# ScalarE copies the mask before it saves the second lot's lower halves

## What was changed

In ScalarE's list for a step the byte copy of the mask now stands ahead of the copies of lot 1's lower halves, which before were made at the end of the step before. The copies of lot 0 and of the values for the next step still follow, and the slots of other work still come last.

```diff
             def keep_pay(q, k):
                 if q:
                     act.wait_ge(d_hi[k], q)
-                if q == LAST_LEVEL and k == 0:
-                    act.wait_ge(d_hi[1], q)
+                if q == LAST_LEVEL:
+                    act.wait_ge(d_hi[1 - k], q)
...
             keep_v(0)
             keep_pay(0, 0)
-            keep_pay(0, 1)
             for s in range(SR):
                 mask_copy(act, s)
+                keep_pay(s, 1)
                 if s + 1 < SR:
                     keep_v(s + 1)
                     keep_pay(s + 1, 0)
-                    keep_pay(s + 1, 1)
-                for _ in range(SLOTS):
+                for _ in range(slots):
                     next(beside, None)
```

More of the change, by code:

```diff
@@ L1003, in wide_mask, with d_sync @@
             return pmask.bitcast(mybir.dt.uint32)[:, at:at + n].unsqueeze(2).to_broadcast([P, n, NP])
-        def d_sync(sp, t, beside):
+        def d_sync(sp, t, beside, slots=SLOTS):
             count = [0] * 4
@@ L1017, in d_sync, with d_scalar @@
                 sp.wait_ge(d_mst[i], 16 * count[i])
-        def d_scalar(act, b, beside):
+        def d_scalar(act, b, beside, slots=SLOTS):
             def keep_v(q):
@@ L1051, in d_scalar, with d_vector @@
                 pass
-        def d_vector(dve, b, beside):
+        def d_vector(dve, b, beside, slots=SLOTS):
             def compare(q):
@@ L1106, in d_vector @@
                 upper(s, 1)
+                for _ in range(4, slots):
+                    next(beside, None)
             for _ in beside:
@@ L1460, in u_first_scalar @@
             for w in range(NP):
-                yield from pace.to(12 + 12 * w)
+                yield from pace.to(14 + 12 * w)
                 act.wait_ge(u_ld[w], 16)
```

## The program it belongs to

```python
# x: (32, 32, 56, 56) f32; hw = 56 * 56 = 3136
q = _conv1x1(x, w_qkv)
cat = jnp.concatenate([_dwconv(q, w_dw3, 1), _dwconv(q, w_dw5, 2), _dwconv(q, w_dw7, 3)], axis=1)
qkv = _conv1x1(cat, w_fuse) + b_fuse[None, :, None, None]
q1, k1, q2, k2, v = jnp.split(qkv, 5, axis=1)
vf = v.reshape(b, c, hw)
idx = jnp.argsort(vf, axis=-1)
vs = jnp.take_along_axis(vf, idx, axis=-1)
gat = lambda t: jnp.take_along_axis(t.reshape(b, c, hw), idx, axis=-1)
out1 = _reshape_attn(gat(q1), gat(k1), vs, temperature, True)
out2 = _reshape_attn(gat(q2), gat(k2), vs, temperature, False)
inv = jnp.argsort(idx, axis=-1)
out1 = jnp.take_along_axis(out1, inv, axis=-1).reshape(b, c, h, w)
out2 = jnp.take_along_axis(out2, inv, axis=-1).reshape(b, c, h, w)
out = _conv1x1(out1 * out2, w_proj)
```

## Where the time went without the edit

| | before |
|---|---|
| median of three executions | 18009.14 us (18008.18 to 18010.84) |
| profiled execution | 18008.69 us, span 18006.8 us |
| VectorE busy | 16276.2 us (90%) |
| ScalarE busy | 8032.3 us (45%) |
| TensorE busy | 6767.3 us (38%) |
| L1085, lower halves, VectorE | 3945.8 us in 1456 copies |
| L1092, upper halves, VectorE | 3915.4 us in 1456 copies |
| L1035, `keep_pay`, ScalarE | 3065.6 us in 1456 copies |
| L989, `mask_copy`, ScalarE | 818.0 us in 624 copies, 1311 ns each |

### One profiled run, no edit

The page is one execution under the profiler, slowest core; times in us unless marked ns, Lnnn a source line. Parts: engine busy times, 40 slices in busy tenths (PEclk is TensorE's granted clock), DMA queues, the critical chain, the costliest instruction groups (busy, mean ns, idle before and its releaser), DMA issues.

```text
span 18006.8 us, 107675 instructions
## 1 busy us (share of the span) xinstructions
PE 6767.3 (38%) x40644; PEld 2815.6 (16%) x40644; DVE 16276.2 (90%) x10433; ACT 8032.3 (45%) x5679; POOL 0.2 (0%) x4
## 2 busy tenths in 40 slices
PE   6888835650026325513622632551461200200000
PEld 4444411210012111101201211110120100100000
DVE  6999988999989989989998998998999898897978
ACT  0000013444444454444444444445445446877854
POOL 0000000000000000000000000000000000000000
PEclk9999978875558657756856865775685655655555
DMA  0000022100001000000100100000000001122232
GB/s 18 24 13 24 12 48 74 44 22 10 10 9 37 14 9 29 22 9 21 30 9 9 38 14 9 30 22 9 25 26 9 20 17 31 49 73 63 66 77 63
DMA packets 298001, 510.04 MB, mean 28 GB/s; under 512 B 54684, under 2 KB 258684, under 8 KB 287412
## 3 DMA queue, kind: packets, MB, share of 16 engines
q1 hardware_dynamic: 297460, 502.90, 9.8%
HBM read 298.39 MB, written 204.33 MB: 28 GB/s over the span
## 4 chain that ended last, share of the span: by engine, by line
DVE 58%; ACT 10%; issue 8%; PE 4%; DMA 1%; SPq 1%; DVEq 0%; ACTq 0%
DVE arena L1092 21%; DVE arena L1085 21%; DVE psum L1061 4%; DVE arena L1069 3%; DVE arena L1561 3%; PE psum L1343 3%; ACT arena L1035 2%; ACT arena L1508 2%; DVE arena L1559 2%; ACT masks L989 1%; DVE arena L1076 1%; ACT arena L1217 1%; ACT arena L1200 1%; DVE arena L1412 1%; ACT arena L1518 1%
## 5 line engine op out<-in xcount | busy, mean ns | idle before, releaser
L1035 ACT ACTIVATE arena<-arena 128x4096 f32<-128x4096 f32 (+26 forms) x1456 | 3065.6, 2125 | 5405.1 <-DVE arena L1092 5404.4
L1085 DVE COPY_PREDICATED arena<-psum,arena 128x4096 f32<-128x4096 uint32 (+26 forms) x1456 | 3945.8, 2726 | 528.3 <-ACT masks L989 527.2
L951 PE MATMUL psum<-arena,wt 128*32 128x448 f32 x31360 | 3369.5, 593 | 2046.7 <-ACT arena L967 1188.3
L1092 DVE COPY_PREDICATED arena<-psum,arena 128x4096 f32<-128x4096 uint32 (+26 forms) x1456 | 3915.4, 2704 | 42.0
L1296 PE MATMUL psum<-ident,arena 128*112 128x128 f32 x896 | 202.9, 394 | 4147.6 <-ACT arena L1217 3051.2
L951 PEld LDWEIGHTS psum<-arena,wt 128*32 128x32 f32 x31360 | 1043.4, 118 | 4375.3 <-issue 2794.0
L1561 DVE COPY_PREDICATED arena<-arena 128x2048 f32<-128x2048 uint8 (+28 forms) x364 | 972.1, 2686 | 241.0 <-ACT arena L1518 240.9
L1025 ACT ACTIVATE arena<-arena 128x1568 f32<-128x1568 f32 (+21 forms) x912 | 902.1, 1025 | 612.2 <-DVE arena L1076 532.6
L1061 DVE TENSOR_TENSOR psum<-arena 128x1568 f32<-128x1568 f32 (+21 forms) x912 | 1007.5, 1133 | 144.8 <-ACT arena L1025 59.6
L731 PE MATMUL psum<-arena 128*128 128x392 f32 x3072 | 1053.6, 496 | 32.3 <-DVE arena L633 32.2
L1076 DVE TENSOR_TENSOR arena<-arena 128x1568 f32<-128x1568 f32 (+21 forms) x912 | 1002.8, 1126 | 21.5
(11 more groups left out here) (127 smaller groups left out, 7291.6 us busy)
## 6 DMA issues: line engine op xcount, KB each, us to landing
arena<-xpad SPq DMA_DIRECT2D x896, 108.5 KB, 2.4
xpad<-arena SPq DMA_DIRECT2D x8, 1924.0 KB, 7.0
arena<-in_x SPq DMA_DIRECT2D x8, 1568.0 KB, 10.3
x3d<-arena SPq DMA_DIRECT2D x8, 1568.0 KB, 5.2
prodd<-arena SPq DMA_DIRECT2D x8, 1568.0 KB, 5.2
arena<-prodd SPq DMA_DIRECT2D x8, 1568.0 KB, 14.0
arena<-x3d SPq DMA_DIRECT2D x8, 1568.0 KB, 9.3
out<-arena SPq DMA_DIRECT2D x64, 196.0 KB, 4.5
```

What stands on the lines that cost most here:

```text
L951: last = nc.tensor.matmul(psum[C * b:C * b + C, n % C_BANKS, 0:CROWS * W], wt[:, g, C * w:C * w + C], cx[i % 2][b][:, y0:y0 + CROWS, x0:x0 ...
L1035: last = nc.scalar.activation(packed_view(ptmp, here, piece, NP), pair_views(pay[b], piece, NP)[0], ACT.Copy)
L1085: last = nc.vector.copy_predicated(lo, wide_mask(q, piece, at), hi)
L1092: last = nc.vector.copy_predicated(hi, wide_mask(q, piece, at), packed_view(ptmp, here, piece, NP))
```

## Expected

VectorE was taken to bound the row sort. Of its 527 us wait for the byte copy 140 us stay and 387 us go, with some us perhaps lost to overlap, giving 17625 us, range 17540 to 17730 us.

## On the chip

Run time went down by 2.3%.

The kernel after the change takes 17597.43 us (median of four executions, 17590.44 to 17605.58), the one before 18009.99 us (four executions, 18008.18 to 18011.62): a ratio of 0.9771, 95% interval 0.9754 to 0.9788. That is 413 us less, inside the forecast range of 17540 to 17730 us and 28 us under the forecast of 17625 us. In lines of the kernel after, L1060, L1068 and L1075 are the three operations on the values, L1084 and L1091 the predicated copies (lower and upper halves), L1344 is a TensorE product of the attention, and L1562 belongs to the undoing of the sort.

A forecast was written before the change was run, and what follows sets the result against it.

The forecast's parts named there:

- Two savings: Row sort: ScalarE's byte copy passes lot 1's copy, and slots start sooner; about 3 us saved in steps like 8017 us.
- a step of 5.20 us of waiting: Step at 8017 us: slots begin 2.9 us sooner, at 8020.2, so VectorE's 5.20 us wait becomes about 2.3.
- heavy steps: Row sort steps with four slot operations: ten in each of seven rounds keep about 2 us each, 140 us in all.
- The sum: VectorE's byte copy wait in the row sort: 527 less 140 us that stay, so 387 us go.
- the step of the prediction on overlap: Row sort: overlap with other reads may cost back some us of the saving.
- The strongest counter-case: Earlier slots wait with the byte copy behind, or overlap slows predicated copies 8%, 630 us: near 18250 us; slower: chance 0.02.
- light steps: Row sort steps with one eviction in the slots: they lose their whole wait for the byte copy.

## Afterwards

### Why the prediction was right

**The cause.** VectorE bounds the row sort, and its large wait was for ScalarE's byte copy of the mask. That copy came late because it stood in ScalarE's list behind ScalarE's copy of the second lot's lower halves (lot 1's copy) and behind the slots, four operations at most of other work, and these began only when VectorE was through with the step. The change puts the byte copy ahead of lot 1's copy and lets the slots begin sooner. After the change this wait is 165.8 us instead of 527.2 us, which is 361.4 of the 418.2 us by which the profiled span fell. The byte copy itself is as long as before (1296 ns against 1311 ns); it starts earlier.

**Two savings and not one.** The prediction held that the byte copy gains by passing lot 1's copy and also by the slots' earlier start, as these no longer wait for VectorE's last predicated copy of the step. Both are shown. With the new order but the slots held back until that copy, the kernel took 17728.26 us and the wait was 281.5 us. With the slots early but the byte copy still behind lot 1's copy it took 17756.89 us and the wait was 329.9 us. Alone they save 245.7 and 197.3 us of the wait, together 361.4 us and not 443.0. Most of the difference of 81.6 us lies in 86 steps with short waits, 0.7 us in the mean, which lose them whole, 61.5 us together, to either of the two.

**The arithmetic of one step.** It was forecast that a step of 5.20 us of waiting, read from the trace of before, would keep about 2.3 us. It kept 2.35 us. With the order alone the same step waited 3.43 us, where 5.20 less lot 1's copy of 1.90 us is 3.30. With the early slots alone it waited 4.07 us, where 5.20 less 1.07 us (lot 1's two predicated copies, 2.22 + 2.25 us, less lot 0's copy of 3.40) is 4.13. For this step the mechanism is right to a tenth or two of a microsecond. It does not give the size of the others: over the 72 steps that still wait after the change, the saving runs from 1.33 to 4.49 us with a mean of 2.62, and in 35 of them the early slots alone saved under 0.35 us.

**What stays.** The prediction let heavy steps, in which ScalarE has four operations of other work, keep 140 us: ten steps in each of seven rounds at 2 us. The measured wait is 165.8 us in 72 steps: nine in each of the seven rounds, a tenth in the first six of these, and three more in the last. So the number of steps was right, and the 2 us should have been 2.3 in the mean. The steps differ widely, from 0.2 to 6.6 us, so that one figure for all of them came out this near is in part luck. The largest are steps in which ScalarE evicts the first attention's products. VectorE's timeline after the change, two of them in one round, which before waited 9.45 and 7.59 us:

```profile
7909.43 4.42 DVE L1084 COPY_PREDICATED arena<-psum,arena 128x3968 f32<-128x3968 uint32 x1 [6.22 <-ACT masks L989]
...
7933.13 4.70 DVE L1084 COPY_PREDICATED arena<-psum,arena 128x4096 f32<-128x4096 uint32 x1 [3.68 <-ACT masks L989]
```

ScalarE's own timeline in the first of the two:

```profile
7898.28 1.56 ACT L1210 ACTIVATE arena<-psum 128x392 f32<-128x392 f32 x2
7904.56 0.87 ACT L1210 ACTIVATE arena<-psum 128x392 f32<-128x392 f32 x1 [4.72 <-PE psum L1344]
7907.19 0.87 ACT L1210 ACTIVATE arena<-psum 128x392 f32<-128x392 f32 x1 [1.76 <-PE psum L1344]
7907.85 1.47 ACT L989 ACTIVATE masks<-psum 128x1519 uint8<-128x1519 f32 x1
```

Here 6.5 us of the slots are ScalarE's wait for TensorE's products, with the byte copy queued behind. That was so before too:

```profile
8054.49 0.87 ACT L1209 ACTIVATE arena<-psum 128x392 f32<-128x392 f32 x1 [4.87 <-PE psum L1343]
8057.12 0.87 ACT L1209 ACTIVATE arena<-psum 128x392 f32<-128x392 f32 x1 [1.76 <-PE psum L1343]
```

That it is the start of the slots that leaves this wait was shown by moving them further ahead, behind lot 1's copy: the wait fell to 0.0 us and the time to 17447.76 us. In the same step ScalarE still waited 4.50 and 1.74 us for TensorE's products then, but its slots ended before the mask was due.

**The terms that were missed.** The sum was 387 us from the byte copy's wait alone, with a few us to be given back by overlapping reads; that wait gave 361 us. Two entries that the sum had at nothing, or as a cost, made up for it; that the time came within 28 us of the forecast is in part luck. The wait for TensorE's last products fell from 106.1 to 85.0 us. It is the early slots that bring this: the kernel with only them has 84.8 us, the one with only the order 93.4 us. It fits that TensorE's idle time ahead of these products which ended with one of ScalarE's evictions fell from 414.4 to 339.5 us. And VectorE's busy time fell by 28.4 us where some us were to be given back: the step of the prediction on overlap had the wrong sign. The two kinds of predicated copies took 3932.1 + 3903.3 us, 25.8 us less than before. The prediction looked at what ScalarE does beside these copies. That overlap did grow, from 2417 to 3109 us, but the copies' time goes with how long TensorE's convolution products run beside them, and that fell from 2439 to 1904 us (the last section has the figures).

**The strongest counter-case did not come.** No step of the after trace has VectorE waiting for lot 1's copy: its list of waits has no entry for L1035, and in the step of 2.35 us the lower halves of lot 1 follow the upper halves of lot 0 at once (7868.91 + 4.00, next start 7872.81). The slots' waits for TensorE with the byte copy behind them, the other half of the case, are there, but they were there before and are not longer now: 98.3 us in all for the first attention's products, against 99.0. Copies slower by 8% were feared, a figure taken from no row; they became 0.3% faster. The Trainium skill's page "PSUM — Partial Sum Buffer", section "Engine vs sequencer instructions", says that the queues of ScalarE and VectorE are strictly first in, first out. The trace agrees: before, in the step that waited 5.20 us, the mask was there at 8023.05 (8021.35 + 1.70) and its byte copy started at 8030.10, behind an eviction and four squares. The same page, section "PSUM bank collisions raise a hardware error", forbids two engines in one bank and quadrant at a time, reads included. No run here shows such a collision. VectorE's predicated copies, which read the mask, stand behind the byte copy in every kernel here, so what can be changed is when the byte copy comes, and not that VectorE comes after it.

**The rest of the edit.** The copies that start two slots later in the last round are worth nothing measurable: with them put back alone the kernel took 17604.13 us.

### What to carry to other kernels

When the limiting engine waits for a short instruction of another engine, look at what stands ahead of that instruction in its queue, and write down when each of those can start at the earliest: here the 1.4 us byte copy was late through a copy that nobody needed for another 8 us, and through filler work that stood behind a wait for the end of the step. Put the short instruction first and the filler directly behind it. Work one heavy step through to a tenth of a microsecond to test the mechanism, and then several others before multiplying: a saving that is whole in light steps and partial in heavy ones cannot be read from the total of the wait, and here the heavy ones kept between 0.2 and 6.6 us each. And when work moves in time, ask of every engine, not only of the one whose list changes, what it will now run beside.

### What the runs showed of the hardware that was not expected

The same predicated copy on VectorE takes longer when TensorE's convolution products (L951) run beside it. The form with 104 copies of each kind, in the sort's stretch (3300 to 15100 us) of the kernel after (busy us, mean ns, idle before):

```profile
L1084 DVE COPY_PREDICATED arena<-psum,arena 128x4096 f32<-128x4096 uint32 x104 | 489.5, 4707 | 51.9 <-ACT masks L989 51.9
L1091 DVE COPY_PREDICATED arena<-psum,arena 128x4096 f32<-128x4096 uint32 x104 | 487.4, 4686 | 3.3
```

The same stretch and form, in the kernel with the slots right behind lot 1's copy:

```profile
L1084 DVE COPY_PREDICATED arena<-psum,arena 128x4096 f32<-128x4096 uint32 x104 | 496.2, 4771 | 0.0
L1091 DVE COPY_PREDICATED arena<-psum,arena 128x4096 f32<-128x4096 uint32 x104 | 491.2, 4723 | 3.3
```

That is 1.4% and 0.8% more for the same copies; over both kinds and all forms 7835.4 us became 7899.2 us, 64 us given back out of 192 us of waits saved.

One copy of one step in both kernels shows what goes with it. In the kernel after, no other compute engine works beside it:

```profile
5899.91 2.41 DVE L1084 COPY_PREDICATED arena<-psum,arena 128x2172 f32<-128x2172 uint32 x1
```

With the slots moved, ScalarE is idle beside it again, but TensorE works on the convolution all through it:

```profile
5878.60 4.68 PE L951 MATMUL psum<-arena,wt 128*32 128x448 f32 x48
5879.52 2.75 DVE L1084 COPY_PREDICATED arena<-psum,arena 128x2172 f32<-128x2172 uint32 x1
```

Over all 2912 predicated copies of a kernel, their time follows their overlap with the convolution products and not their overlap with ScalarE's work (us; TensorE's ends are modelled):

| kernel | the copies | beside convolution products | beside ScalarE |
|---|---|---|---|
| early slots alone | 7831.2 | 1895 | 2825 |
| after | 7835.4 | 1904 | 3109 |
| order alone | 7847.5 | 2078 | 2780 |
| before | 7861.2 | 2439 | 2417 |
| slots right behind lot 1's copy | 7899.2 | 2668 | 3309 |

Copy by copy, from before to after: 142 copies have over 0.5 us less of these products beside them and as much of ScalarE as before, and they are 150 ns shorter in the mean; 1413 copies have as much of both engines beside them, and they keep their time to within 1 ns. ScalarE has a smaller part: 240 copies with over 0.5 us more of ScalarE's work that touches SBUF alone, and as much of TensorE, are 29 ns longer.

The Trainium skill's page "SBUF — State Buffer", section "SBUF: two separate sides", says that on the engines' side only the port pair which VectorE and GpSimd share causes contention, and that TensorE, ScalarE and VectorE's own pair never wait on anyone. GpSimd is busy 0.2 us in this kernel, so that pair does not explain the difference, and the measurement stands. The predicated copies read their mask from PSUM and the rest from SBUF; the convolution products read SBUF and write PSUM. Which of the two memories TensorE's part comes from was not tried and stays open. No kernel here changed the convolution products alone, so all of this is read from traces and was not put to an experiment of its own.
